# Two transformer layers in one kernel: mean squares of the first layer on another engine, feed-forward of the second layer in halves, and three moves in the queues

### What is the reference?

```python
# first layer: RMS norm, 16 heads of 16, rotary positions, SwiGLU (682 hidden)
h = modulate(rmsnorm(x, norm1_w), sh_msa, sc_msa)
...
attn = softmax(einsum('bnhd,bmhd->bhnm', q, k) * 16 ** -0.5)
o = einsum('bhnm,bmhd->bnhd', attn, v).reshape(B, N, C) @ proj_w.T + proj_b
x = x + g_msa * o
h2 = modulate(rmsnorm(x, norm2_w), sh_mlp, sc_mlp)
x = x + g_mlp * (silu(h2 @ w1.T) * (h2 @ w3.T) @ w2.T)
# second layer: layer norm, 16 heads of 64, GELU (1024 hidden)
x = x + g_msa * attention(modulate(layernorm(x), sh_msa, sc_msa))
x = x + g_mlp * (gelu(modulate(layernorm(x), sh_mlp, sc_mlp) @ W1 + b1) @ W2 + b2)
```

### Which lines change?

In the first layer ScalarE squares the tokens and sums them (`mean_squares`) where VectorE took `bn_stats` and `bn_aggr`; GpSimd adds epsilon ahead of its power. VectorE gates the downward product of the first layer ahead of `normalise` and no longer behind it. In the second layer W1, W2, the tokens `h2` and the activations `hact` are split into halves, and the feed-forward is done as three products of halves: ScalarE and VectorE split the weights once, VectorE splits `h2` and casts `hact`, and GpSimd takes the low half of `hact`. VectorE takes the low half of the attention's tokens too, which GpSimd did. From the second layer on ScalarE casts the query and key tiles (`unit_heads`) ahead of the exponentials, and GpSimd waits in each unit until the maxima are done (`after_maxima`). In VectorE's queue `norm2` and `gate_down` of the second layer stand behind `keep_turned`. W1 gets a place of its own and is loaded at the start of the second layer.

```diff
@@ -468,19 +479,29 @@
                     ins.then_inc(pj_full.sem, 1)
 
             def hidden(n, i):
-                L = n // NB
-                pe.wait_ge(ffn_in[L], 16 * (3 - 2 * L))
+                pe.wait_ge(ffn_in[0], 16 * 3)
                 pe.wait_ge(h2_ok.sem, h2_ok.at(n, 2))
-                if n >= NB and i == 0:
+                bank, full = claim(pe, "hid", n, i)
+                for j in range(2):
+                    c = (2 * (i // 2) + j) * P
+                    for k in range(FT):
+                        ins = mm(bank[:, j * NTOK:(j + 1) * NTOK], (w1[0], w3)[i % 2][:, k, c:c + P], h2[:, k, :], start=(k == 0), stop=(k == FT - 1))
+                ins.then_inc(full, 1)
+
+            def hidden_second(n, i):
+                if n == NB:
+                    pe.wait_ge(wl1_ok, 4)
+                pe.wait_ge(h2l_ok.sem, h2l_ok.at(n, 1))
+                if i == 0:
                     bank, full = R, hid_full.sem
                     pe.wait_ge(dng_ok.sem, dng_ok.at(n - 1, 1))
                 else:
                     bank, full = claim(pe, "hid", n, i)
-                ws, tile = ((w1[0], w3)[i % 2], 2 * (i // 2)) if L == 0 else (w1[1], 2 * i)
                 for j in range(2):
-                    c = (tile + j) * P
+                    c = (2 * i + j) * P
                     for k in range(FT):
-                        ins = mm(bank[:, j * NTOK:(j + 1) * NTOK], ws[:, k, c:c + P], h2[:, k, :], start=(k == 0), stop=(k == FT - 1))
+                        for e, (w, x) in enumerate([(w1_high, 0), (w1_low, 0), (w1_high, 1)]):
+                            ins = mm(bank[:, j * NTOK:(j + 1) * NTOK], w[:, k, c:c + P], h2x[:, x, k, :], start=(k + e == 0), stop=(k + e == FT + 1))
                 ins.then_inc(full, 1)
 
             def down_first(n):
@@ -493,11 +514,13 @@
 
             def down_second(n, t):
                 if t == 0:
-                    pe.wait_ge(w2_in, 16)
-                    pe.wait_ge(a_ok.sem, a_ok.at(n, 4))
+                    if n == NB:
+                        pe.wait_ge(wl2_ok, 4)
+                    pe.wait_ge(al_ok.sem, al_ok.at(n, 4))
                     pe.wait_ge(pjg_ok.sem, pjg_ok.at(min(n + 1, PASSES - 1), 1))
                 for k in range(HID[1]):
-                    ins = mm(R[:, t * D:(t + 1) * D], hact[:, k, t * P:(t + 1) * P], w2[1][:, k, :], start=(k == 0), stop=(k == HID[1] - 1))
+                    for e, (x, w) in enumerate([(hact_high, w2_high), (hact_low, w2_high), (hact_high, w2_low)]):
+                        ins = mm(R[:, t * D:(t + 1) * D], x[:, k, t * P:(t + 1) * P], w[:, k, :], start=(k + e == 0), stop=(k + e == HID[1] + 1))
                 if t == TT - 1:
                     ins.then_inc(dn_full.sem, 1)
 
...
@@ -633,10 +656,10 @@
             sp.dma_start(wo[1][:, :, :], ins["W_out"].rearrange("p (k n) -> p k n", k=KO[1])).then_inc(wo_in[1], 16)
 
             for n in range(1, PASSES + 2):
+                if n == NB:
+                    sp.wait_ge(av_full.sem, av_full.at(NB - 1, 2))
+                    sp.dma_start(w1[1], ins["W1"].rearrange("p (k n) -> p k n", k=FT)).then_inc(ffn_in[1], 16)
                 for m in passes(n - 1):
-                    if m == NB:
-                        sp.wait_ge(a_ok.sem, a_ok.at(NB - 1, 3))
-                        sp.dma_start(w1[1], ins["W1"].rearrange("p (k n) -> p k n", k=FT)).then_inc(ffn_in[1], 16)
                     sp.wait_ge(dng_ok.sem, dng_ok.at(m, 0))
                     sp.wait_ge(x2b_ok.sem, x2b_ok.at(m, 0))
...
@@ -666,10 +689,16 @@
 
             def spread1(n):
                 pool.wait_ge(ms1.sem, ms1.at(n, 1))
+                if n < NB:
+                    g.tensor_scalar(msq[:, :], msq[:, :], EPS[0], None, ALU.add).then_inc(me1.sem, 1)
+                    pool.wait_ge(me1.sem, me1.at(n, 1))
                 g.tensor_tensor(rstd[:, :], msq[:, :], mhalf[:, :], ALU.pow).then_inc(rs1.sem, 1)
 
             def spread2(n):
                 pool.wait_ge(ms2.sem, ms2.at(n, 1))
+                if n < NB:
+                    g.tensor_scalar(msq2[:, :], msq2[:, :], EPS[0], None, ALU.add).then_inc(me2.sem, 1)
+                    pool.wait_ge(me2.sem, me2.at(n, 1))
                 g.tensor_tensor(rstd2[:, :], msq2[:, :], mhalf[:, :], ALU.pow).then_inc(rs2.sem, 1)
 
             def gated_bias(n):
@@ -708,9 +737,13 @@
                 i4 = qraw[:, t, :].rearrange("p (q h d) -> p q h d", q=2, d=16)
                 g.tensor_tensor(o4, i4, bcast(cs[:, TT * n + t, 0, :, :], 2, HEADS), ALU.mult).then_inc(m1_ok.sem, 1)
 
-            def low_tokens(n):
-                pool.wait_ge(hh_ok.sem, hh_ok.at(n, 1))
-                g.tensor_tensor(hx[:, n % 2, 1, :, :], h[:, n % 2, :, :], hx[:, n % 2, 0, :, :].bitcast(F32), ALU.subtract).then_inc(hl_ok.sem, 1)
+            def after_maxima(n, u):
+
+                pool.wait_ge(bias_ok.sem, bias_ok.at(n, u + 1))
+
+            def low_hidden(n, i):
+                pool.wait_ge(ah_ok.sem, ah_ok.at(n, i + 1))
+                g.tensor_tensor(hact_low[:, 2 * i:2 * i + 2, :], hact[:, 2 * i:2 * i + 2, :], hact_high[:, 2 * i:2 * i + 2, :].bitcast(F32), ALU.subtract).then_inc(al_ok.sem, 1)
 
             def low_heads(n, t):
 
@@ -721,6 +754,9 @@
             for n in range(-2, PASSES + 2):
                 b, d, e, f = n - 1, n - 2, n + 1, n + 2
                 for u in range(UNITS):
+                    if n >= NB:
+                        for m, w in unit_at(n, u + 2):
+                            after_maxima(m, w)
                     if u == 0:
                         for m in first(e):
                             low_heads(m, 1)
@@ -735,11 +771,11 @@
                     if u == 4:
                         for m in passes(b):
                             add_projected(m)
-                        for m in second(e):
-                            low_tokens(m)
-                        for m in passes(b):
+                        for m in first(b):
                             spread2(m)
                     if u == 5:
+                        for m in second(b):
+                            spread2(m)
                         for m in first(f):
                             cos_part(m, 0)
                             cos_part(m, 1)
@@ -751,6 +787,10 @@
                     if u == 7:
                         for m in first(d):
                             add_down(m)
+                    if u in (0, 2):
+                        for m in second(d):
+                            low_hidden(m, u)
+                            low_hidden(m, u + 1)
 
         @block.scalar
         def _(act):
@@ -770,6 +810,24 @@
                     a.activation(dst[:, ft, :], bank[:, ft * NTOK:(ft + 1) * NTOK], ACT.Identity,
                                  bias=ab[:, n // NB, j + 2 + ft, n % NB:n % NB + 1], scale=ab[:, n // NB, j + ft, n % NB:n % NB + 1]).then_inc(ok.sem, 1)
 
+            def mean_squares(n, to, ms, ok):
+
+                for t in range(TT):
+                    ins = a.activation(to[:, t, :], X[:, n, t, :], ACT.Square, scale=D ** -0.5, accum_out=ms[:, t:t + 1])
+                ins.then_inc(ok.sem, 1)
+
+            def norm1_squares(n):
+                act.wait_ge(x_in[n], 16)
+                act.wait_ge(h_ok.sem, h_ok.at(n, 0))
+                act.wait_ge(rs1.sem, rs1.at(n, 0))
+                mean_squares(n, xn, msq, ms1)
+
+            def norm2_squares(n):
+                act.wait_ge(x2_ok.sem, x2_ok.at(n, 1))
...
@@ -863,16 +929,20 @@
                             keep_weighed(m, v)
                     for m in second(n):
                         keep_turned(m, u)
-                    for m, v in unit_at(n, u + 2):
-                        for m in second(m):
-                            unit_exps(m, v)
-                    for m, v in unit_at(n, u + 3):
-                        for m in second(m):
-                            unit_heads(m, v)
+                    for what, ahead in ((unit_exps, 2), (unit_heads, 3)) if n < NB else ((unit_heads, 3), (unit_exps, 2)):
+                        for m, v in unit_at(n, u + ahead):
+                            for m in second(m):
+                                what(m, v)
+                    if u == 4:
+                        for m in first(b):
+                            norm2_squares(m)
                     for m in first(n):
                         if u % 2 == 0:
...
@@ -1016,12 +1089,7 @@
                     ins = v.bn_aggr(ag[:, t, :], st[:, t, :])
                 ins.then_inc(st_ok_.sem, 1)
                 dve.wait_ge(st_ok_.sem, st_ok_.at(n, 2))
-                if L == 0:
-                    v.tensor_tensor(ms, ag[:, :, 0], ag[:, :, 0], ALU.mult).then_inc(st_ok_.sem, 1)
-                    dve.wait_ge(st_ok_.sem, st_ok_.at(n, 3))
-                    v.scalar_tensor_tensor(out=ms, in0=ms, scalar=EPS[0], in1=ag[:, :, 1], op0=ALU.add, op1=ALU.add).then_inc(ms_ok.sem, 1)
-                else:
```

(114 more changed lines are left out.)

### What did one profiled run look like?

One profiled execution on the slowest core, in us unless ns is written; L12 is line 12 of the kernel. 1 busy time (PEld: TensorE's weight loads), 2 busy tenths in 40 slices (PEclk: granted clock), 3 DMA queues, 4 the chain that ended last, 5 costly groups with the idle time before them and its releaser, 6 DMA issues.

```text
span 931.8 us, 16923 instructions
## 1 busy us (share of the span) xinstructions
PE 832.9 (89%) x6288; PEld 649.0 (70%) x6288; DVE 600.4 (64%) x1472; ACT 446.8 (48%) x1174; POOL 140.8 (15%) x137
## 2 busy tenths in 40 slices
PE   4747689998999988878988999999999999999997
PEld 1335457777667767667877788788787887887775
DVE  4675886968779674765665566666665665664710
ACT  2225445454453453545443745637456457465421
POOL 1211222112122020101000101011111010110111
PEclk8768789999999999989999999999999999999999
DMA  8240000000000000000010101001000010010000
GB/s 308 85 186 2 1 12 1 19 1 19 18 1 19 1 18 18 1 2 12 6 46 19 50 1 36 1 2 35 1 19 18 1 36 1 1 35 1 15 22 34
DMA packets 12544, 25.71 MB, mean 28 GB/s; under 512 B 2040, under 2 KB 7184, under 8 KB 11952
## 3 DMA queue, kind: packets, MB, share of 16 engines
q1 hardware_dynamic: 12464, 24.63, 7.8%
HBM read 22.46 MB, written 2.16 MB: 26 GB/s over the span
## 4 chain that ended last, share of the span: by engine, by line
PE 68%; DVE 19%; ACT 5%; issue 5%; DVEq 0%; POOL 0%; POOLq 0%; ACTq 0%
PE T L483 9%; PE T L340 8%; PE V L445 6%; PE T L363 6%; PE R L466 6%; PE R L500 6%; PE T L352 6%; DVE nm L1060 5%; PE T L382 4%; PE T L319 3%; PE T L491 2%; ACT pt L828 2%; ACT pt L818 2%; PE R L483 2%; PE T L393 2%
## 5 line engine op out<-in xcount | busy, mean ns | idle before, releaser
L828 ACT ACTIVATE pt<-T,negb 128x256 f32<-128x256 f32 x256 | 117.8, 475 | 58.5 <-DVE negb L1069 58.4
L483 PE MATMUL T<-h,ffn 128*128 128x256 f32 x576 | 135.3, 386 | 3.5 <-ACT pt L828 1.7
L1091 DVE TENSOR_TENSOR qk<-T,qk 128x512 fp32r<-128x512 f32 x64 | 44.3, 691 | 129.0 <-ACT qk L794 129.0
L483 PEld LDWEIGHTS T<-h,ffn 128*128 128x128 f32 x576 | 107.8, 192 | 21.1 <-issue 6.0
L340 PE MATMUL T<-hx,w_high 128*128 128x256 f32 x512 | 108.1, 294 | 4.1 <-issue 2.2
L818 ACT ACTIVATE pt<-T 128x512 f32<-128x512 f32 x128 | 66.1, 604 | 75.4 <-PE T L416 75.4
L840 ACT COPY osb<-V 128x256 f32<-128x256 f32 x64 | 23.9, 373 | 161.0 <-PE V L445 160.5
L1060 DVE TENSOR_REDUCE nm<-T 128x2 f32<-128x512 f32 x128 | 79.4, 682 | 32.4 <-PE T L393 30.8
L1078 DVE TENSOR_SCALAR pt<-pt,rinv 128x256 f32<-128x256 f32 x256 | 95.5, 436 | 2.2
L1066 DVE TENSOR_REDUCE negm<-T 128x2 f32<-128x512 f32 x128 | 82.0, 681 | 16.0 <-PE T L352 15.9
L340 PEld LDWEIGHTS T<-hx,w_high 128*128 128x128 f32 x512 | 84.4, 192 | 4.6 <-issue 4.4
(11 more groups left out here) (143 smaller groups left out, 1420.2 us busy)
## 6 DMA issues: line engine op xcount, KB each, us to landing
g<-gates SPq DMA_DIRECT2D x24, 256.0 KB, 3.3
w_raw<-in_W_qkv SPq DMA_DIRECT2D x1, 3072.0 KB, 9.8
X<-in_x SPq DMA_DIRECT2D x8, 256.0 KB, 10.4
ffn<-in_W SPq DMA_DIRECT2D x2, 1024.0 KB, 6.3
out<-X SPq DMA_DIRECT2D x8, 256.0 KB, 2.5
w_raw<-in_adaT SPq DMA_DIRECT2D x2, 768.0 KB, 5.8
w_raw<-in_W_mod SPq DMA_DIRECT2D x2, 768.0 KB, 8.6
wo<-in_W_out SPq DMA_DIRECT2D x1, 1024.0 KB, 12.0
```

Source lines behind the costliest of these rows:

```text
L483: ins = mm(bank[:, j * NTOK:(j + 1) * NTOK], ws[:, k, c:c + P], h2[:, k, :], start=(k == 0), stop=(k == FT - 1))
L828: ins = a.activation(weight(n, 2 * u + hh)[:, c], bank[:, c], ACT.Exp, bias=negb[:, u % 2, hh, t:t + 1], scale=SCALE[1], accum_out=rsum[:, ...
```

### How long did it take before?

| | before |
|---|---|
| time, median of 3 runs | 933.77 us (932.62 to 933.97) |
| profiled execution | 933.61 us, span 931.8 us |
| tensor engine (PE) | 832.9 us, 89% of the span |
| weight loads (PEld) | 649.0 us, 70% |
| vector engine (DVE) | 600.4 us, 64% |
| scalar engine (ACT) | 446.8 us, 48% |
| GpSimd (POOL) | 140.8 us, 15% |
| chain that ended last | PE 68%, DVE 19%, ACT 5%, issue 5% |
| one exponential with sum, 128x256 (ACT, L828) | 475 ns |
| one addition of 128x512 on GpSimd (L686) | 1268 ns |

### What was predicted before the run?

TensorE was taken to bound the second layer, and waits through VectorE's in-order queue about half of a first-layer pass. Net gains of about 12 us and 12 us from 933.97 us gave 909 us, 8 times in 10 between 898 and 922.

### What happened to the run time?

Slower: a run takes 1.0% more time than it did.

The changed kernel takes 942.64 us (median of five runs, 940.36 to 945.70) against 933.97 us before (five runs, 932.62 to 934.75): a ratio of 1.010, with a 95% interval of 1.0078 to 1.0123. It is slower, by about 9 us (1%), where 25 us less had been forecast.

A forecast was written before the change was run, and what follows sets the result against it.

The forecast's parts named there:

- the cost of the cast order: Second layer, ScalarE's queue: no term in the sum; casts delaying the exponentials appeared only in the case for 940 us.
- net gain of 12 us: Second layer: 14 us from cheaper feed-forward products, less 2 us in the last pass, net about 12 us.
- scenario for the other side: Token halving stalls VectorE, casts delay exponentials, over 3 us every second-layer pass; first layer swaps waits: 940 us; slower 0.07.
- the halving of tokens on VectorE: Second layer: said to stall VectorE in front of the next maxima, part of the over 3 us a pass.
- products of halves: Second-layer feed-forward: three at 378 ns against 433 ns per f32 product, 32 a pass, 1.8 us in each of 8 passes.
- The work that the prediction feared on VectorE: Second layer: some 4 us a pass more on VectorE, by estimate, said to fit into its idle third.
- the end: Last pass: new casts and a GpSimd subtraction of about 1.3 us that nothing covers, 2 us in all.
- the first layer: Taking both norms' statistics from VectorE frees 2.6 us in each of 8 passes, 20 us, of which 12 count.

### Why was the prediction wrong?

**The main cause.** The change put ScalarE's cast of the next query and key tile ahead of the exponentials in its in-order queue. The cast has to wait until TensorE has done that unit's query and key product, so the exponentials started some 1.9 us later in the unit looked at (3.77 instead of 1.90 us behind ScalarE's copy before them) and 1.1 us later in the mean (2.47 instead of 1.41), and they hold the PSUM banks into which TensorE's next value and upward products go. TensorE waited 20.3 us for exponentials between 520 and 880 us, in a stretch where it sets the time; before it had waited for none. With this one order undone the changed kernel took 921.96 instead of 942.64 us, a second-layer pass 60.6 instead of 64.3 us. With this one order put into the kernel before, and nothing else of the change, the time rose by 16.8 us to 950.17 us, with the same 11.8 and 8.5 us of waits. So the slowdown is not the price of the halves.

**The step that failed: the cost of the cast order.** The prediction gave the second layer a net gain of 12 us and left the order of casts and exponentials out of that sum, as if it cost nothing. It named the delayed exponentials only in its scenario for the other side, as 3 us a pass in every second-layer pass, and gave any slowdown a chance of 0.07. The cost that came was 3.1 us a pass in the kernel before and 3.7 in the changed one (64.3 against 60.6 us). The trace of before could have priced it: in the unit looked at, TensorE finished the product that the cast reads 1.24 us after ScalarE had finished its copy (652.68 against 651.44 us), so a cast put there waits that long, and the exponentials behind it wait with it. The page of before shows VectorE idle for 129.0 us until this cast was done (L1091), the longest such figure of its queue; that makes the move look good, and the move did bring it down to 56.9 us, but on an engine that does not set the time here. An instruction that waits for late work, put ahead of one that is ready, passes its wait on. That scenario named the halving of tokens on VectorE as well; that half of it was wrong, since the kernel with all the halves and the exponentials first has no such wait in its steady passes. The 940 us that the scenario gave come near the measured 942.64 us partly by luck: half of its reason was wrong, and the end of the run, which lost 6.9 us where 2 had been counted, was not in it.

**Right, but sized too small: products of halves.** The prediction put three products of halves at 378 ns against 433 ns for an f32 product, 1.8 us a pass. Back to back they take 360 ns, 2.3 us a pass for 32 products. With the exponentials first a pass fell from 63.5 to 60.6 us, 2.9 us, with GpSimd's wait in it as well, and to 61.5 us, 2.0 us, without that wait. The changed places of the second layer's norm and gating, the low half of the attention's tokens on VectorE and the place of W1 are in both figures; none of them was run alone. The work that the prediction feared on VectorE did fit: with the exponentials first VectorE was busy for 40.45 of 60 us between 590 and 650 us, against 39.53 before, and TensorE for 59.56.

**Not in the sum at all: GpSimd's wait for the maxima.** The prediction gave it no price. With it removed from the kernel that has the exponentials first, the time rose from 921.96 to 930.98 us, 9.0 us; in the profiled executions 1.4 us of the difference came before the wait does anything, so it is worth some 7 to 9 us there. What it avoids can be seen in the trace of the kernel before (POOL is GpSimd):

```profile
672.78 1.70 DVE L1078 TENSOR_SCALAR pt<-pt,rinv 128x256 f32<-128x256 f32 x2
...
672.80 1.27 POOL L686 TENSOR_TENSOR X<-X,pg 128x512 f32<-128x512 f32 x1 [13.59 <-DVE pg L1177]
```

Two scalings take 1.70 us, one of them 1.44, beside a GpSimd addition of 1.27 us that starts with them; alone one takes 0.35. In the kernel before, 21 of 256 scalings are stretched to over 1.1 us, and each of them lies over a GpSimd addition into the residual; in the changed kernel not one is.

**Sized too small: the end.** The prediction gave the last pass 2 us for casts that nothing covers. In the changed kernel the gap from VectorE's gating of the last projection to its last downward gating grew from 24.9 to 31.8 us, 6.9 us. By the chain of waits three things make it: the halves' casts and subtractions, some 4.2 us; the norm, which the change put behind the gating in VectorE's queue and which the last pass then has to wait for, 2.35 us; and TensorE's granted clock, 0.77 of full speed between 910 and 925 us where it was 1.00 between 905 and 920 us before. At that clock the last upward products took 8.0 us, and the last downward product 7.5 us (granted clock 0.68 between 925 and 930 us), where 48 records each at 120 ns would take 5.8, so the cheaper products gave nothing back here. Some of the VectorE steps were long because GpSimd ran beside them: the subtraction of the tokens' halves took 1.63 us, where the other seven passes' took 0.69. With the norm put ahead of the gating in the last two rounds alone, the kernel with the exponentials first went from 921.96 to 915.76 us.

**Sized far too large: the first layer.** The prediction counted 12 of 20 us that the mean squares take off VectorE. With this part alone put into the kernel before (the mean squares on ScalarE, and the downward gating ahead of the normalising), the time fell by 1.3 us by the medians (932.75 to 931.46 us; ratio 0.998, 0.9966 to 0.9992). The reading of the chain was right in kind: a full pass fell by 1.2 us, from 40.0 to 38.8 us. But VectorE's gatings of the projection lie a full 40.0 us apart only three times, and of the 6.2 us won at the sixth projection 4.5 were left at the seventh and 2.2 at the eighth, behind the change of layers. Work taken off the chain does not come back in full where other waits end next; here it brought 1.2 of 2.6 us in a pass, and a later stage took back over half of that. Why it did is not shown.

### What carries over to other kernels?

A move in an in-order queue is priced by two questions: how late is the thing that the moved instruction waits for, and whose buffers does the instruction behind it hold. Each of them deserves a term in the sum, however short the instruction: a cast of 0.6 us ahead of the exponentials cost 17 to 21 us, about what the 256 products of halves save at their measured rate (256 x 73 ns = 19 us). Put what is ready first, undo such moves one by one before judging a change as a whole, and look at the last pass by itself, where casts that are free in the steady state stand on the path.

### What did the runs show of the hardware?

VectorE's scaling of one SBUF tile into the same tile slows fourfold, from 0.35 to 1.45 us, when a GpSimd addition runs beside it; it finishes about 0.15 us after the addition. The Trainium skill, page "SBUF — State Buffer", section "Who interferes with whom", says that such a VectorE instruction and a GpSimd instruction can need the same port pair, and that the later one then blocks until the first is done. The traces agree in the length of the block, though not always in who came first: of the 21 slowed scalings of the kernel before, nine started 0.12 to 0.55 us after the addition, but twelve started 0.02 or 0.03 us ahead of it by the records and were still the ones that waited. At the end of the changed kernel two scalings of the norm take 1.67 us beside an addition of 1.30 us, and the subtraction of the tokens' halves, which reads two SBUF tiles, takes 1.63 instead of 0.69 us beside the next addition.

```profile
909.87 1.67 DVE L1096 TENSOR_SCALAR xn<-X,aggr,rstd 128x256 f32<-128x256 f32 x2
...
910.09 1.30 POOL L730 TENSOR_TENSOR X<-X,dg 128x512 f32<-128x512 f32 x1 [3.45 <-DVE dg L1272]
...
913.60 1.29 POOL L721 TENSOR_TENSOR X<-X,g 128x512 f32<-128x512 f32 x1 [2.21 <-DMA g<-gates]
913.80 1.63 DVE L1175 TENSOR_TENSOR h2x<-h,h2x 128x512 fp32r<-128x512 f32 x1
```

I had also not expected products of halves to start every 120 ns for 256 columns (twelve records in 1.44 us, at a granted clock of 1.00), where each of the two records of an f32 product takes 216 ns.
